# Attention scores and maxima on halves of the TensorE rows, with keys projected per head pair

### What is the reference?

```python
def _attention(x, cond, wq, wk, wv, wo, bo):          # x (8, 256, 128)
    q = (x @ wq).reshape(B, Sq, 16, 64)
    k = (cond @ wk).reshape(B, Sk, 16, 64)
    v = (cond @ wv).reshape(B, Sk, 16, 64)
    attn = jnp.einsum('bqhd,bkhd->bhqk', q, k) * 64 ** (-0.5)
    attn = jax.nn.softmax(attn, axis=-1)
    out = jnp.einsum('bhqk,bkhd->bqhd', attn, v).reshape(B, Sq, 1024)
    return out @ wo + bo
h = _layernorm(x, g1, b1)
x = _attention(h, h, wq1, wk1, wv1, wo1, bo1) + x
h = _layernorm(x, g2, b2)
x = _attention(h, cond, wq2, wk2, wv2, wo2, bo2) + x  # cond (8, 1601, 96)
h = _layernorm(x, g3, b3)
a, gate = jnp.split(h @ w_ff1 + b_ff1, 2, axis=-1)
x = a * jax.nn.gelu(gate, approximate=False) @ w_ff2 + b_ff2 + x
```

### Which lines change?

The weight product `a` is gone. Queries (all 128 rows: 64 of the even head, 64 of the odd) are projected per pair. In cross attention the keys of a pair are projected too, in four pieces (512, 512, 512 and 66 columns), and split into high and low parts; in self attention the keys come with the queries. Scores and maxima contract over 64 rows: the even head uses rows 0 to 63 of the array, the odd head rows 64 to 127, in turn, each with a bank of its own. A score bank holds two key tiles of one head; 13 tiles make 7 groups. The maxima enter by a matmul of 512 columns with a row of ones (`one_row` and `mrow`, 64 rows, zero but for one). The score matmuls have 256 columns. Three score banks stay, and scores, exponentials and low parts now run one group (or one head) ahead. The maxima come in 8 rounds of two matmuls, up to two pairs ahead.

```diff
-    CROSS = Stage("cross", CT, [P] * (CT - 1) + [sh.CLAST], DC + 1, DC, 2, 4, 16, 4,
-                  [t % NSB for t in range(CT)] + [(t + 1) % NSB for t in range(CT)])
+    cross_groups = [(t, t + 1) for t in range(0, CT - 1, 2)] + [(CT - 1,)]
+    CROSS = Stage("cross", cross_groups, [P] * (CT - 1) + [sh.CLAST], DC + 1,
+                  [i % NSB for i in range(2 * NP_ * len(cross_groups) - 1)] + [1], SQ)
+    KX = [0, 4 * P, 8 * P, 12 * P]
+    KW = [4 * P, 4 * P, 4 * P, SKE - 12 * P]
+        K_STEPS = {0: 0, 2: 1, 4: 2, 5: 3}
+        OUT_STEP, Q_STEP = 1, 6
...
+            def queries(st, pr, bank=None):
...
+                for m in range(st.q_cols // SQ):
+                    ins = three(bank[:, m * SQ:(m + 1) * SQ], w_hi[:, m, cols], w_lo[:, m, cols],
+                                zt_hi[:, kp, :], zt_lo[:, kp, :])
+            def keys(pr, c, bank=m_ps):
...
+                three(bank[:, 0:KW[c]], w_hi[0:DC, 1, cols], w_lo[0:DC, 1, cols],
+                      ct_hi[:, x], ct_lo[:, x]).then_inc(k_ready, 1)
+            def round_maxima(pr, r):
...
+                for h in range(PAIR):
+                    half = ROW_HALF[h]
+                    mm(mx_ps[h][:, 0:MXW[x]], q_hi[half, k, c * P:(c + 1) * P],
+                       kt_hi[half, pr.hp % 2, MX0[x]:MX0[x] + MXW[x]], start=True, stop=True).then_inc(s["mx_ready"], 1)
...
-                    mm(dst, kh, q_hi[0:r, k, :], start=True, stop=False)
-                    mm(dst, kh[0:st.qrows], q_lo[0:st.qrows, k, :], start=False, stop=False)
-                    mm(dst, kl, q_hi[0:st.qrows, k, :], start=False, stop=True).then_inc(s["scores_ready"], 1)
+                    for h in range(PAIR):
+                        half = ROW_HALF[h]
+                        shift = mrow[half, k:k + 1, :].to_broadcast([64, len(tiles), SQ])
+                        dst = banks[h][0:kr, 0:n].rearrange("p (t q) -> p t q", q=SQ)
+                        mm(dst, one_row[half, 0:kr], shift, start=True, stop=False)
+                    for i, t in enumerate(tiles):
+                        for term in range(3):
+                            for h in range(PAIR):
+                                half = ROW_HALF[h]
+                                kh, kl = key_tile(half, pr, t, kr)
+                                ends = term == 2 and i == len(tiles) - 1
+                                ins = mm(banks[h][0:kr, i * SQ:(i + 1) * SQ], kl if term == 2 else kh,
+                                         (q_lo if term == 1 else q_hi)[half, k, 0:SQ], start=False, stop=ends)
...
             def values(pr, g):
-                    pe.wait_ge(s["plo_done"], pr.g * st.nt + t + 1)
+                    pe.wait_ge(s["plo_done"], 2 * (pr.g * st.ng + g) + 2)
...
+                def body_cross(pr, last):                       # TensorE
+                    for g in range(st.ng):
+                        before, after = rounds(pr, g, last)
+                        for x in before:
+                            round_maxima(*x)
+                        nxt = group_ahead(st, pr, g, last)
+                        if nxt:
+                            scores(*nxt)
+                        for x in after:
+                            round_maxima(*x)
+                        for what, arg in middle(pr, g, last):   # keys, outputs, queries, next batch
...
+                        values(pr, g)
+                def body_cross(pr, last):                       # VectorE
+                    for g in range(st.ng):
+                        before, after = rounds(pr, g, last)
+                        low_part(pr, g, 1)
+                        for x in before + after:
+                            round_max(*x)
+                        nxt = group_ahead(st, pr, g, last)
+                        if nxt:
+                            low_part(*nxt, 0)
+                        for what, arg in middle(pr, g, last):
+                            if what == "k":
+                                keys(*arg)
...
```

More of the change, by code:

```diff
@@ L78, with __init__, unit, bank @@
 class Stage:
-    def __init__(self, name, nt, krows, drows, qrows, ahead, nq, mx_groups, mx_per_batch, ring):
+    def __init__(self, name, groups, krows, drows, ring, q_cols):
         self.name = name
-        self.nt = nt
+        self.groups = groups
+        self.ng = len(groups)
         self.krows = krows
         self.drows = drows
[L86 to L90, removed]
-        self.ring = ring
[L93 to L102, removed]
+        self.ring = ring
+        self.q_cols = q_cols
+    def unit(self, g, h):
+        return 2 * g + h
+    def bank(self, hp, g, h):
+        return self.ring[(hp * 2 * self.ng + 2 * g + h) % len(self.ring)]
+    def back(self, hp, g, h):
+        n, i = len(self.ring), hp * 2 * self.ng + 2 * g + h
         return next(k for k in range(1, n + 1) if self.ring[(i - k) % n] == self.ring[i % n])
+    def slot(self, hp, g):
+        return (hp * self.ng + g) % 2
+    def rows(self, g):
+        return self.krows[self.groups[g][0]]
 class Pair:
@@ L248, in pairs @@
             batch(B - 1, B - 1, True)
[L250 to L264, removed]
@@ L284, in share @@
[L284 to L325, removed]
@@ new lines, in mx_count, with is_first, first_cross, rounds @@
+        def mx_count(st, pr, r):
+            return (pr.g * ROUNDS[st] + r) * 2
+        def is_first(pr):
+            return isinstance(pr.g, int) and pr.g == 0
+        def first_cross():
+            return [("ct", 0), ("ct", 1), ("ct", 2), ("z", None), ("ct", 3), ("q", 0), ("k", (0, 0)), ("k", (0, 1)),
[3 rows of a table added]
+        K_STEPS = {0: 0, 2: 1, 4: 2, 5: 3}
+        OUT_STEP, Q_STEP = 1, 6
+        def rounds(pr, step, last):
+            one, two = pr.next(1, last), pr.next(2, last)
+            if is_first(pr):
+                found = [(one, 2 * step), (one, 2 * step + 1)] if step < 4 else [(two, 2 * step - 8), (two, 2 * step - 7)]
+                before, after = found[:1], found[1:]
+            elif step == 0:
+                before, after = [(one, 6)], [(one, 7)]
+            else:
+                before, after = [], [(two, step - 1)]
+            return [x for x in before if x[0]], [x for x in after if x[0]]
@@ new lines, in middle @@
+        def middle(pr, step, last):
+            found = []
+            two, three = pr.next(2, last), pr.next(3, last)
+            if two and step in K_STEPS:
+                found.append(("k", (two, K_STEPS[step])))
+            if step == OUT_STEP and not is_first(pr):
+                found.append(("out", None))
+            if three and step == Q_STEP:
+                found.append(("q", three))
+            if not last and pr.hp == 5:
+                if step == 3:
+                    found.append(("z", None))
+                if step == 6:
+                    found.append(("ct", 0))
+            if not last and pr.hp == 6 and step in (0, 3, 4):
+                found.append(("ct", (0, 3, 4).index(step) + 1))
+            return found
@@ new lines, in body_self @@
+                def body_self(pr, last):
+                    nxt, four = group_ahead(st, pr, 0, last), pr.next(Q_AHEAD[st], last)
+                    if not is_first(pr):
+                        u_copy(pr.g - 1, (pr.hp - 1) % 2)
+                    if not (isinstance(pr.g, int) and pr.g < 2):
+                        scale_out(s, pr.g - 2)
+                    if nxt:
+                        exponentials(*nxt, 0)
+                    if four:
+                        queries(st, four)
+                    if nxt:
+                        exponentials(*nxt, 1)
+                    if not last and pr.hp == 3:
+                        z_parts(st, pr.b + 1, (pr.bs + 1) % 2)
@@ new lines, in body_self @@
+                def body_self(pr, last):
+                    nxt, three, four = group_ahead(st, pr, 0, last), pr.next(3, last), pr.next(4, last)
+                    if three:
+                        head_max(three, 0)
+                    low_part(pr, 0, 1)
+                    if three:
+                        head_max(three, 1)
+                    if nxt:
+                        low_part(*nxt, 0)
+                    if four:
+                        queries(st, four)
+                    if not last and pr.hp == 3:
+                        z_parts(st, pr.b + 1, (pr.bs + 1) % 2)
+                    if not is_first(pr):
+                        denominators(st, pr.g - 1)
+                    other_work(pr, last, 0)
@@ L898, in attention @@
-                for what, arg in start(st):
-                    if what == "q":
-                        queries(arg)
-                    if what == "b":
-                        b_product(STAGES.index(st), arg)
-                    if what == "mx":
-                        maxima(*arg, FIRST_MX[st])
-                for pr, t in first_tiles(st, LEAD_DVE):
-                    low_part(pr, t)
-                pairs(dve, st, body)
+                            if what == "ct":
```

(140 more changed lines are left out.)

731 lines of the change are left out of this document (359 added, 372 removed), and 6 rows, old and new, of tables (FILLS, nxt).

### Where does the old version spend its time?

The page is one execution under the profiler, slowest core; times in us unless marked ns, Lnnn a source line. Parts: engine busy times, 40 slices in busy tenths (PEclk is TensorE's granted clock), DMA queues, the critical chain, the costliest instruction groups (busy, mean ns, idle before and its releaser), DMA issues.

```text
span 1923.0 us, 32394 instructions
## 1 busy us (share of the span) xinstructions
PE 1876.9 (98%) x9436; PEld 1521.4 (79%) x9436; DVE 1469.3 (76%) x2899; ACT 1327.5 (69%) x2786; POOL 284.8 (15%) x327
## 2 busy tenths in 40 slices
PE   6999999899999999999999999999999999999998
PEld 6888888678778777777777777777887878777776
DVE  5777776587878787878787878787878788777764
ACT  4888888456677766666667666766776776767672
POOL 1333333200100010001000100010001011101011
PEclk9999999799999999999999999999999999999999
DMA  5000000010000000000000000000000000000000
GB/s 121 2 2 0 0 0 1 1 30 1 1 1 14 1 1 14 1 1 1 15 1 1 1 14 1 1 1 15 1 1 1 14 1 1 1 1 1 1 1 22
DMA packets 97006, 14.17 MB, mean 7 GB/s; under 512 B 88976, under 2 KB 96016, under 8 KB 96848
## 3 DMA queue, kind: packets, MB, share of 16 engines
q1 hardware_dynamic: 94240, 11.90, 4.2%
q10 hardware_dynamic: 2608, 0.34, 0.2%
HBM read 10.89 MB, written 1.05 MB: 6 GB/s over the span
## 4 chain that ended last, share of the span: by engine, by line
PE 93%; DVE 3%; issue 2%; DMA 1%; ACT 1%; SPq 0%; DVEq 0%; POOL 0%; ACTq 0%
PE bank L988 13%; PE bank L989 13%; PE bank L990 13%; PE bank L1166 11%; PE bank L1167 11%; PE bank L1168 11%; PE bank L1149 10%; PE bank L1096 6%; PE bank L1145 1%; DVE mxp L853 1%; DVE p_lo L868 1%; PE bank L1036 1%; PE bank L1272 1%; PE bank L1002 1%; SPq L398 0%
## 5 line engine op out<-in xcount | busy, mean ns | idle before, releaser
L626 ACT ACTIVATE p<-bank 128x512 f32<-128x512 f32 (+1 forms) x960 | 581.7, 606 | 318.1 <-PE bank L1168 317.6
L868 DVE TENSOR_TENSOR p_lo<-p,p_hi 128x512 fp32r<-128x512 f32 (+1 forms) x960 | 687.1, 716 | 22.3 <-ACT p_hi L627 15.3
L853 DVE TENSOR_REDUCE mxp<-bank 128x1 f32<-128x400 f32 (+1 forms) x1024 | 559.5, 570 | 188.7 <-PE bank L1149 171.2
L627 ACT ACTIVATE p_hi<-bank 128x512 fp32r<-128x512 f32 (+1 forms) x960 | 581.5, 606 | 0.0
L1166 PE MATMUL bank<-q_hi,ct_hi 97*128 97x512 f32 (+1 forms) x832 | 333.1, 400 | 6.6 <-ACT p_hi L627 4.2
L988 PE MATMUL bank<-p_hi,cn_hi 128*97 128x512 f32 (+1 forms) x832 | 337.6, 406 | 0.8 <-DVE p_lo L868 0.8
L1167 PE MATMUL bank<-q_lo,ct_hi 96*128 96x512 f32 (+1 forms) x832 | 332.4, 399 | 0.0
L1168 PE MATMUL bank<-q_hi,ct_lo 96*128 96x512 f32 (+1 forms) x832 | 330.3, 397 | 0.0
L990 PE MATMUL bank<-p_hi,cn_lo 128*97 128x512 f32 (+1 forms) x832 | 328.1, 394 | 0.0
L989 PE MATMUL bank<-p_lo,cn_hi 128*97 128x512 f32 (+1 forms) x832 | 328.1, 394 | 0.0
L1149 PE MATMUL bank<-ct_hi,q_hi 96*128 96x400 f32 (+1 forms) x1024 | 314.6, 353 | 8.2 <-DVE mxp L853 7.7
(11 more groups left out here) (106 smaller groups left out, 1938.8 us busy)
## 6 DMA issues: line engine op xcount, KB each, us to landing
q_hi<-negm SPq DMA_DIRECT2D x512, 0.5 KB, 2.0
craw<-in_ctx SPq DMA_DIRECT2D x8, 576.0 KB
raw<-in_L_xattn_wq SPq DMA_DIRECT2D x2, 512.0 KB, 4.6
wo<-in_L_xattn_wo SPq DMA_DIRECT2D x2, 512.0 KB, 8.1
out<-xs SPq DMA_DIRECT2D x4, 256.0 KB, 2.3
xs<-in_x SPq DMA_DIRECT2D x1, 896.0 KB, 14.9
raw<-in_L_xattn_wk SPq DMA_DIRECT2D x1, 512.0 KB, 5.7
raw<-in_L_xattn_wv SPq DMA_DIRECT2D x1, 512.0 KB, 6.9
```

The lines of the kernel that those rows point to most:

```text
L626: nc.scalar.activation(p_32[0:kr, k, :], s_ps[bank][0:kr, :], ACT.Exp, scale=SCALE)
L627: nc.scalar.activation(p_hi[0:kr, k, :], s_ps[bank][0:kr, :], ACT.Exp, scale=SCALE).then_inc(s["exp_done"], 1)
L853: v.tensor_reduce(mxp[:, k, n // 4, n % 4:n % 4 + 1], mx[n % len(mx)][:, 0:MXW[n % 4]], AX.X, ALU.max).then_inc(s["mx_read"], 1)
L868: v.tensor_tensor(out=p_lo[0:kr, k, :], in0=p_32[0:kr, k, :], in1=p_hi[0:kr, k, :].bitcast(F32), op=ALU.subtract).then_inc(s["plo_done"], 1)
```

### How long did it take before?

| | before |
|---|---|
| time, median of 3 | 1925.89 us |
| the profiled execution's own time, and its span | 1924.74 us, 1923.0 us |
| TensorE busy, 9436 matmul records | 1876.9 us (98%) |
| VectorE busy | 1469.3 us (76%) |
| ScalarE busy | 1327.5 us (69%) |
| chain that ended last: TensorE's share | 93% |
| 120 to 330 us (self attention), busy TensorE / VectorE / ScalarE of 210 us | 210.00 / 157.96 / 177.55 us |
| 330 to 1890 us (nearly all cross attention), the same of 1560 us | 1535.95 / 1217.26 / 1063.03 us |
| ScalarE exponentials, 128x512 | 2 x 960, 606 ns each |
| VectorE low parts, 128x512 | 960, 716 ns each |
| VectorE maxima, 128x400 | 1024, 570 ns each |

### What did the forecast say?

The prediction took TensorE, busy in 98% of the span, as the bound: 77 us less in cross attention, 20 us less in self attention, about 10 us taken back for slack, giving 1838 us, between 1745 and 1945 us.

### Did it help?

The kernel now needs 19.4% more time.

The changed kernel takes 2298.55 us (median of 4 runs, 2297.02 to 2305.7) against 1925.71 us for the kernel before (median of 4 too, one run more than in the table above): 1.1944 times as long, 95% interval 1.1919 to 1.1969. The forecast was 1838 us with a range that ended at 1945 us.

A forecast was written before the change was run, and what follows sets the result against it.

The forecast's parts named there:

- Matmuls on the two row halves overlap: TensorE: weight products on halves take 0.07 us each, output products on all rows 0.13 us; read as overlap of the halves.
- Scores 9.4 to 6.3 us, maxima and queries 1.7 us less, per pair: Cross attention, TensorE per head pair: scores 9.4 to 6.3 us, maxima 2.9 to 1.5 us, queries 0.7 to 0.4 us.
- Key products 2.2 us per pair: Cross attention, work added to TensorE: key products, 9 x 0.24 = 2.2 us per pair.
- 14 changes between half and whole rows at 0.1 us: Cross attention, time added to TensorE: 14 changes per pair, each about 0.1 us, 1.4 us together.
- TensorE's net, 77 us less in cross attention: Savings less key products and changes of rows: -1.2 us per pair, -77 us in 64 pairs.
- the 4.8 us saved per pair: Cross attention, TensorE: the forecast saving on scores, maxima and queries together, before added key products and changes of rows.
- Self attention, 20 us less of TensorE: Scores and maxima save up to 0.6 us per pair, 0.3 counted since ScalarE is then nearly full: -20 us.
- 10 us for less slack: About 10 us taken back: VectorE, at about 21 us per pair, nears TensorE; groups of two tiles leave less slack.
- The strongest way to slower, values behind a key split, 1985 us: Values wait for the second head's low part behind a key split: 1 us more per pair; slower in all had 0.22.

### Why was the prediction wrong?

The main cause of the outcome, 2298.55 instead of 1925.71 us, has two parts of about equal size. First, two waits for VectorE in TensorE's queue, one per pair in each attention, and the 1.2 GHz clock behind them, in cross attention above all (0.93 of 2.4 GHz there on average): with the second round of maxima in the first step of a cross-attention pair, and the queries of self attention, moved behind the values, no work taken away, the kernel took 2098.19 us, 200 us less. Second, the other 173 us: TensorE's work did not shrink, and its queue kept more small waits. With both moves made TensorE was still busy 57 us longer than in the kernel before and idle 117 us longer.

- *Matmuls on the two row halves overlap.* Right. Two matmuls of 256 columns on different halves take 0.12 us, on the same half 0.23 us; with both heads on one half the kernel took 2406.06 us where, with the two moves made, it took 2098.19: 308 us more.
- *Scores 9.4 to 6.3 us, maxima and queries 1.7 us less, per pair.* Right by the distances between matmuls: a group of two tiles takes 0.95 us without the change of rows.
- *Key products 2.2 us per pair.* Too small: 2.6 us of TensorE, measured by leaving them out (162 us for 62 pairs). The sum had the three pieces of 512 columns and not the fourth, of 66, whose three matmuls take 0.12 us each, as long as one of 256 columns.
- *14 changes between half and whole rows at 0.1 us.* Too small: only the side behind the change was counted. There is another 0.09 us before it. Ten more changes per pair cost 88 us, 0.14 us each, and by the distances between matmuls a change costs some 0.19 us: 2.0 to 2.7 us per pair, not 1.4.
- *TensorE's net, 77 us less in cross attention.* Wrong: with the second round moved, so that the pause is gone, TensorE is busy 1536 us there, at a clock of 0.99, where it was busy 1479 us before. That is 57 us more and 134 us off the forecast. The two terms above were too small by 0.4 and by 0.6 to 1.3 us per pair, which is some 60 to 105 us of it, so the 4.8 us saved per pair went into keys (2.6 us) and changes of rows (2.0 to 2.7 us). The rest was not taken apart.
- *Self attention, 20 us less of TensorE.* This did not come either: TensorE was busy 308.1 us there against 308.6 before, and 306.1 with both moves. The forecast counted no changes of rows there.
- *10 us for less slack.* This is the step that failed most. The forecast set VectorE's 21 us per pair beside TensorE's busy time and did not follow the order of the queues. TensorE went from 13.3 us idle in cross attention to 162.3 us, and from 2.4 to 88.5 us in self attention: 235 us where the term had 10.
- *The strongest way to slower, values behind a key split, 1985 us.* Wrong wait. The values stood behind a round of maxima in one attention and behind the queries in the other; for low parts, behind key splits or not, TensorE waited 33 us in all, against 120 and 82 us for the two. Only with both moves made are low parts the longest wait, 61 us.
- The forecast had no term for the clock. In cross attention the pauses cost 78 us beyond their own length, found in two ways: the same 10929 matmuls were busy 78 us less without the pause, and with dummy products in the pause the kernel ran 44 us faster although it did about 128 us more work (an estimate: 549 matmuls at 0.233 us).

What is left open: what makes the smaller waits after both moves, 104 us of idle TensorE in cross attention where there were 13. Of the kernel's time then, GpSimd's split of the next batch's context accounts for 28 us (2070.23 us with most of it left out), further rounds moved behind the values for 16 us and the place of the layer norm for 12 us more; scores two tiles ahead instead of three, tried in the old kernel, cost 18 us there. How far the rest is the coarser groups as such was not separated.

### What carries over to other kernels?

Where one engine is busy 98% of the time, a change that removes its work must also keep its queue fed: for each matmul that has a wait, ask what stands behind it in the queue, and whether two rounds through one bank stand in one step. Price a change of the array's mode on both sides, and a new product by its number of matmuls and not only its columns. When idle time and busy time both grow, look at the granted clock behind the pauses: the same matmuls took 78 us longer here.

### What did the runs show of the hardware?

The two row halves of TensorE keep step by themselves: with three matmuls of one half and then three of the other in the queue, the trace shows them starting together every 0.12 us, and the kernel took 2092 us, where it took 2098 with the halves in turn.

A pause of TensorE of 1.78 us was followed by 3.35 us at a granted clock of 0.51 (1.2 GHz), although TensorE had been at work again for 1.6 us when it began.

VectorE's low part, which reads two tensors from SBUF, took 2.63 us instead of 0.68 beside a GpSimd operation of 2.11 us that reads SBUF; a key split of the same size, with one input from PSUM, kept its 0.68 us beside a GpSimd operation of 2.75 us. Without these GpSimd operations the longest low part was 1.22 us. The Trainium skill, "SBUF — State Buffer", section "SBUF: two separate sides", says of the port pair that these two engines share that whoever starts first holds it for the whole instruction and the other blocks; the trace agrees, with low parts ending 0.55 us behind the operation that was there first.
